# Rotation and attention in one stage, scores first in a cycle, values stationary and turned probabilities moving

## The chip, the core and the metric

The kernel runs on one core of one Trainium2 chip. The core's engines work side by side, each through its own queue in order, and meet at semaphores: PE (matrix products into the accumulation memory `ps`), DVE (vector operations), ACT (activations and copies), POOL (GpSimd, a second vector engine, which works on SBUF here) and SP (issues transfers). The metric is the device time of one execution in microseconds (us); several are taken and the median counts. One further execution is recorded by the profiler, and all times of single instructions come from that one.

## The reference, cut to what matters

The model takes 32 images of 3 x 96 x 96, cuts each into 36 patches of 768 numbers, maps them to 256 channels, and puts two class tokens ahead: 38 tokens an image (`T`), 1216 in all. A recurrent cell with eight heads runs over the tokens, then comes causal attention with rotary positions (16 heads of 16 channels, image by image), then a layer of eight experts of which each token takes two. The change touches the attention:

```python
q = (x @ wq).reshape(B, S, HEADS, HEAD_DIM).transpose(0, 2, 1, 3)   # k, v alike
q = q * cos + _rotate_half(q) * sin                                  # k alike
scores = jnp.einsum('bhqd,bhkd->bhqk', q, k) * scale
scores = jnp.where(causal, -jnp.inf, scores)
attn = jax.nn.softmax(scores, axis=-1)
out = jnp.einsum('bhqk,bhkd->bhqd', attn, v)
out = out.transpose(0, 2, 1, 3).reshape(B, S, EMBED)
return out @ wo
```

## The kernel before, in words

The program is a sequence of stages, each with one instruction stream for each engine: a front stage, the scan of the recurrent cell over 38 steps, the cell's output, rotation, attention (with the output projection and the router's logits), router, experts. A stage ends when all engines have come to its end. All arithmetic around the change is in float32. Loops are unrolled in Python or run on the engine (`Fori`, two turns in its body); the order on an engine is the order in which the code is written, and the waits (`wait_ge`) are written by hand.

*Rotation* (`rotary_stage`, L875). The normalised tokens lie as channels by tokens in `xnT`. Eight cells (four chunks of 304 tokens by two halves of the channels) each take four products (L893): queries and keys, and both with the channels of a head's halves exchanged. DVE multiplies them by the cosine and sine tables into `t1` and `t2` (L910), POOL adds the two (L920) into `qr` and `kr`. `t1`, `t2` and the four banks of `ps` are double-buffered by the cell's parity.

*Attention* (`attention_stage`, L925). The work goes over 16 pairs of images; each image of a pair has 64 rows (`SLOT`) of the 128 partitions. POOL prepares a pair (L981): a copy of the queries (L984), four products of the keys with a mask of heads (L989), so that one product gives the scores of eight heads, and a copy of the tokens for the values (L994); buffers alternate with the pair's parity, and it waits for the scores and the values two pairs back. In cycle c the engines work on different pairs, which `has(c, loop, lag)` tells: lag 0 is pair c, lag 1 is pair c-1, lag 2 pair c-2.

- PE, in this order: transposes of the results of pair c-2 (L1008), transposes of the probabilities of pair c-1 (L1015), scores of pair c (L1025), values of pair c (L1034), and the product of probabilities and values of pair c-1 (L1043). In that product the turned probabilities are stationary (64 columns) and the values move (32 columns, two heads); the 16 products of a pair go through the 64 columns of one image and then of the other.
- DVE: sum and inverse of the exponentials of pair c-1 (L1143, L1145), then mask, maximum and subtraction for pair c (L1152, L1156, L1158), then the results of pair c-1 times the inverse sums (L1164), 256 elements out of `ps`.
- ACT: results of pair c-2 into `attnT` (L1093), turned probabilities of pair c-1 out of `ps` (L1097), values of pair c into blocks with zeros (L1108), exponential of pair c (L1114).

After the last pair, PE waits for `at_out` and starts the output projection (L1055). The two stages, the double buffers' waits and the order on the engines can be read in full here:

## Time and profile before

| | us |
|---|---|
| median of three runs | 803.74 (802.19 to 804.1) |
| the profiled execution | 797.72 |
| its span, from first to last instruction | 795.9 |

Of the span, PE is busy 636.2 us, POOL 370.8, DVE 359.9 and ACT 300.2. The span is the stretch between the first and the last recorded instruction; the execution's own time is 1.8 us longer. The profiled execution was 6.0 us faster than the median of the timed ones. In the 40 slices of the page (each 19.9 us; a digit is a share in tenths) rotation and attention lie in slices 19 to 26:

```profile
PE   4988758877888788459858888814999999999990
DVE  2567745555666556362456767374111111111114
ACT  1344435544555555560025454531222222222220
POOL 3577558878999899002476653001222222222210
PEclk9999978989999999688979999965999999999996
```

PEclk is the TensorE clock that was granted. It has two levels, 1.2 and 2.4 GHz, and the digits are means over a slice in tenths of the higher one.

### The profile page before, as it was taken

Reading aid. Unit: us, or ns where it says so; the run is one execution under the profiler, and the core shown is the slowest. Engines: PE = TensorE matmul, PEld = TensorE weight load, DVE = VectorE, ACT = ScalarE, POOL = GpSimd, SP = SyncE. Lnnn points to the kernel's source line nnn. Section 1 sums busy time; section 2 is a strip of 40 time slices with the busy share of each in tenths; the row PEclk is TensorE's granted clock in tenths of the full one; section 3 lists DMA queues with packets and bytes.
Section 4 is the critical chain, followed back from the end, with each engine's and each line's share of the span. In section 5 each row is a group of like instructions: output and inputs, shape, how many; then the busy total and the mean of one; then the engine's idle time right before and its main releaser. Section 6 shows DMA issues by size and latency. Waiting matters only on the chain. (4 is left out here: it accounts for less than half of the span.)

```text
span 795.9 us, 13260 instructions
## 1 busy us (share of the span) xinstructions
PE 636.2 (80%) x4600; PEld 402.7 (51%) x4601; DVE 359.9 (45%) x735; ACT 300.2 (38%) x641; POOL 370.8 (47%) x350
## 2 busy tenths in 40 slices
PE   4988758877888788459858888814999999999990
PEld 3654423333333333236647677712666666666660
DVE  2567745555666556362456767374111111111114
ACT  1344435544555555560025454531222222222220
POOL 3577558878999899002476653001222222222210
PEclk9999978989999999688979999965999999999996
DMA  8256359999999994490000000082000000001106
GB/s 315 90 149 163 94 142 224 220 213 217 236 227 224 213 224 101 156 417 31 1 17 2 0 0 0 0 322 82 27 31 26 29 28 25 27 29 28 27 2 198
DMA packets 47172, 90.64 MB, mean 114 GB/s; under 512 B 18005, under 2 KB 35446, under 8 KB 42136
## 3 DMA queue, kind: packets, MB, share of 16 engines
q1 hardware_dynamic: 43192, 82.85, 38.7%
q0 software_dynamic: 2496, 5.91, 2.4%
q10 hardware_dynamic: 1440, 1.31, 0.5%
q8 instruction: 26, 0.43, 0.2%
q14 instruction: 18, 0.15, 0.1%
HBM read 76.15 MB, written 13.50 MB: 113 GB/s over the span
## 5 line engine op out<-in xcount | busy, mean ns | idle before, releaser
L559 POOL TENSOR_TENSOR new_state<-beta,state 128x1024 f32<-128x1024 f32 x76 | 179.0, 2365 | 29.8 <-DMA beta<-beta_rows 16.8
L1453 PE MATMUL ps<-ueries_or_expert_weights,xT_tile 128*128 x416 | 130.6, 468 | 0.8 <-ACT xT_tile L1491 0.8
L605 DVE TENSOR_TENSOR new_state<-new_state,ps 128x1024 f32<-128x1024 f32 x76 | 92.8, 1221 | 82.7 <-PE ps L637 53.6
L566 ACT ACTIVATE state<-new_state 128x1024 f32<-128x1024 f32 x76 | 80.3, 1057 | 98.0 <-DVE new_state L605 98.0
L1364 POOL DMA_INDIRECT x_tile<-x_rows,token_and_pick_of_slot x26 | 26.9, 1034 | 162.6 <-PE ps L1431 106.3
L1453 PEld LDWEIGHTS ps<-ueries_or_expert_weights,xT_tile 128*128 128x128 f32 x416 | 78.6, 194 | 41.4 <-issue 3.9
L1524 DVE TENSOR_TENSOR hidden<-ps,gate 128x352 f32<-128x352 f32 x52 | 27.3, 524 | 134.0 <-ACT gate L1508 134.0
L637 PE MATMUL ps<-delta,keys_turned 32*128 32x256 f32 x608 | 57.4, 445 | 30.5 <-DVE delta L600 30.1
L1466 PE MATMUL ps<-expert_wd,hiddenT 128*128 (+1 forms) x312 | 76.8, 388 | 1.0 <-ACT hiddenT L1501 1.0
L1466 PEld LDWEIGHTS ps<-expert_wd,hiddenT 128*128 128x128 f32 (+1 forms) x312 | 55.1, 189 | 15.5 <-issue 9.9
L1422 POOL DMA_INDIRECT y_rows<-y_tile,token_and_pick_of_slot x26 | 26.3, 1012 | 76.8 <-DVE y_tile L1530 76.8
L637 PEld LDWEIGHTS ps<-delta,keys_turned 32*128 32x128 f32 x608 | 27.1, 193 | 67.2 <-issue 67.2
L1508 ACT ACTIVATE gate<-ps 128x352 f32<-128x352 f32 x52 | 24.1, 463 | 91.2 <-PE ps L1453 91.2
L619 PE MATMUL ps<-state,ueries_or_expert_weights 128*32 128x256 f32 x608 | 51.7, 414 | 0.0
L627 PE MATMUL ps<-state,ueries_or_expert_weights 128*32 128x256 f32 x608 | 50.0, 402 | 1.8 <-ACT state L566 1.2
L989 POOL TENSOR_TENSOR k_masked<-tanh_squares_or_q_k_rot,head_mask_t 128x304 f32<-128x304 f32 x64 | 50.8, 823 | 0.0
L1499 ACT ACTIVATE hiddenT<-ps 128x640 f32<-128x640 f32 x26 | 18.3, 704 | 73.0 <-PE ps L1444 73.0
L920 POOL TENSOR_TENSOR tanh_squares_or_q_k_rot<-rope_cos,rope_sin 128x304 f32<-128x304 f32 x16 | 13.0, 832 | 66.8 <-DVE rope_sin L910 66.8
L202 PE MATMUL ps<-tok_w,ueries_or_expert_weights 128*128 128x256 f32 x120 | 30.6, 410 | 7.0 <-DMA tok_w<-in_tok_W 7.0
L1108 ACT ACTIVATE v_blocks<-ps 64x256 f32<-64x256 f32 x32 | 12.1, 378 | 63.4 <-PE ps L1034 63.2
L1530 DVE COPY y_tile<-ps 128x256 f32<-128x256 f32 x26 | 11.0, 424 | 54.1 <-PE ps L1466 54.1
L600 DVE TENSOR_TENSOR delta<-ps,same_head 128x256 f32<-128x256 f32 x76 | 31.8, 418 | 8.0 <-PE ps L619 7.6
(215 smaller groups left out, 1029.7 us busy)
## 6 DMA issues: line engine op xcount, KB each, us to landing
beta<-beta_rows SPq DMA_DIRECT2D x38, 1024.0 KB, 14.8
expert_wd<-in_wd SPq DMA_DIRECT2D x1, 6144.0 KB, 18.9
ueries_or_expert_weights<-in_wg SPq DMA_DIRECT2D x8, 704.0 KB
ueries_or_expert_weights<-in_wu SPq DMA_DIRECT2D x8, 704.0 KB
beta_rows<-betas SPq DMA_DIRECT2D x40, 128.0 KB, 2.3
ueries_or_expert_weights<-in_xT SPq DMA_DIRECT2D x10, 384.0 KB, 4.7
y_picks<-y_rows SPq DMA_DIRECT2D x10, 256.0 KB, 4.9
v_rows<-v_parts SPq DMA_DIRECT2D x10, 192.0 KB, 2.0
```

Of the source, the lines that this page charges most:

```text
L202: mm = pe.matmul(ps[:, XW + i % 2, 0:E], x[:, i % RING, c, :], w[:, c, :], start=(c == 0), stop=(c == DC - 1))
L559: pool.tensor_tensor(Tb[a][:], beta[t % AHEAD][:, HALF * W * a:HALF * W * (a + 1)], S[a][:], ALU.mult).then_inc(t_ready[a], 1)
L566: act.activation(S[a][:], Tb[a][:], ACT.Tanh).then_inc(s_ready[a], 1)
L600: dve.tensor_tensor(blocks(D[a][:]), blocks(ps[:, R + a, 0:W]), mask[:].rearrange("q (h i) -> q h i", i=1).broadcast_to([P, NH_CELL, NCELL ...
L605: dve.tensor_tensor(tb, tb, ps[:, U:U + HALF, W * a:W * a + W], ALU.subtract).then_inc(a_ready[a], 1)
L619: mm = pe.matmul(ps[32 * b:32 * b + 32, R + a, 0:W], columns(kbd, t, HALF * a + b), S[a][:, W * b:W * b + W], start=False, stop=True)
L627: mm = pe.matmul(ps[32 * b:32 * b + 32, O, W * a:W * a + W], columns(qbd, t, HALF * a + b), S[a][:, W * b:W * b + W], start=True, stop=True)
L637: mm = pe.matmul(ps[:, U + b, W * a:W * a + W], kts[rows, t % 2, a, :], D[a][rows, :], start=True, stop=True)
L989: mul = pool.tensor_tensor(km[:, s, c, k], keys.broadcast_to([P, HG, T]), mask.broadcast_to([P, HG, T]), ALU.mult)
L1453: mm = pe.matmul(ps[:, bank + k, 0:HALF], xT[:, s, i * P:(i + 1) * P], w[:, ds(e, 1), i, k * HALF:(k + 1) * HALF].rearrange("q a n -> q (a ...
L1466: mm = pe.matmul(ps[:, Y, 0:E], hT[0:w, 1 - s, j, :], wd[0:w, ds(e, 1), j, :].rearrange("q a n -> q (a n)"), start=(j == 0), stop=(j == FULL))
L1524: dve.tensor_tensor(h[:, s, k * HALF:(k + 1) * HALF], ps[:, U + k, 0:HALF], g[:, s, k * HALF:(k + 1) * HALF], ALU.mult).then_inc(h_ready, 1)
```

## The change

It does six things.

1. `rotary_stage` is taken into `attention_stage`: one instruction stream for each engine does both. `t1` now lies in the memory of the scores and `t2` in that of the turned probabilities, so DVE's first mask and ACT's first exponential wait for the last rotary sum (`r_ready`).
2. The fills with zeros (two on DVE, two on POOL) and SP's thirteen loads of router constants stand at the start of the joint stage, ahead of the rotation. ACT does an exponential on one column there, so that the table is loaded.
3. POOL prepares pair 0 behind the sum of the fourth cell (`FIRST_PREPARED = 3`), which completes the first half of the tokens. Pair 1 follows the last sum.
4. On PE, scores of pair c come first in cycle c, then transposes of probabilities of pair c-2, then values of pair c-1, then the product of probabilities and values of pair c-2.
5. The exponentials are normalised before they are turned: DVE multiplies 128 x 608 exponentials in SBUF by the inverse sums (new L1149) in place of 128 x 256 results out of `ps`.
6. In the product the blocks of values are stationary (32 columns) and the turned probabilities move (64 columns); each result lands on 32 partitions, `32*(h % 4)`, as channels by tokens. The transposes of the results and the tile `attn` are gone.

The core of the diff (declarations, the moved rotary code on PE and DVE, which is the same, and the renamed semaphores are cut):

```diff
-    with Mem(nc, "rotary") as m:
-        t1, t2 = m.sb("rope_cos", [P, 2, 2, NW]), m.sb("rope_sin", [P, 2, 2, NW])
...
+    FIRST_PREPARED = 3
+        t1 = sc[:].rearrange("q s h t -> q (s h t)").rearrange("q (s k n) -> q s k n", s=2, k=2)
+        t2 = pt[:].rearrange("q s h n -> q (s h n)")[:, 0:4 * NW].rearrange("q (s k n) -> q s k n", s=2, k=2)
...
-            ring(pool, prepare)
+            for j in range(len(cells)):
+                rotated(j)
+                if j == FIRST_PREPARED:
+                    pool.wait_ge(c_in, 64)
+                    pool.wait_ge(emptied, 2)
+                    pool.wait_ge(r_ready, 2 * j + 2)
+                    prepare(0, 0, True)
+            pool.wait_ge(r_ready, 2 * len(cells))
+            prepare(1, 1, True)
+            with pool.Fori(1, PAIRS // 2) as i:
+                for s in range(2):
+                    prepare(2 * i + s, s, False)
...
             def cycle(c, s, loop):
-                if has(c, loop, 2):
-                    pe.wait_ge(at_ready, c - 1)
...
-                    for e in range(EC):
-                        mm = pe.transpose(ps[:, AT, e * P:(e + 1) * P], at[:, s, e * P:(e + 1) * P], ident[:])
-                    mm.then_inc(at_done, 1)
-                if has(c, loop, 1):
-                    pe.wait_ge(p_ready, c)
...
+                if has(c, loop, 2):
+                    pe.wait_ge(n_ready, c - 1)
+                    if loop or c > 2:
+                        pe.wait_ge(pt_out, c - 2)
+                    for h in range(HEADS // 2):
+                        mm = pe.transpose(ps[:, PT + h // 4, (h % 4) * P:(h % 4 + 1) * P],
+                                          pr[:, s, 2 * h:2 * h + 2, :].rearrange("q h k -> q (h k)"), ident[:])
+                    mm.then_inc(pt_done, 1)
+                if has(c, loop, 1):
+                    pe.wait_ge(x_ready, c)
...
+                if has(c, loop, 2):
+                    pe.wait_ge(pt_out, c - 1)
+                    if loop or c > 2:
+                        pe.wait_ge(at_out, c - 2)
                     for k in range(2):
                         for h in range(HEADS // 2):
-                            mm = pe.matmul(ps[SLOT * k:SLOT * k + SLOT, PV, 32 * h:32 * h + 32],
-                                           pt[:, 1 - s, h, SLOT * k:SLOT * k + SLOT],
-                                           v2[:, 1 - s, k, h].rearrange("q a e -> q (a e)"), start=True, stop=True)
+                            at = (h // 4 * 2 + k) * SLOT
+                            mm = pe.matmul(ps[32 * (h % 4):32 * (h % 4) + 32, PV, at:at + SLOT],
+                                           v2[:, s, k, h].rearrange("q a e -> q (a e)"),
+                                           pt[:, s, h, SLOT * k:SLOT * k + SLOT], start=True, stop=True)
                     mm.then_inc(pv_done, 1)
...
+            act.activation(first_exp[:], ident[:, 0:1], ACT.Exp)
+            act.wait_ge(r_ready, 2 * len(cells))
...
             dve.wait_ge(c_in, 64)
+            dve.wait_ge(r_ready, 2 * len(cells))
...
                 if has(c, loop, 1):
-                    dve.wait_ge(pv_done, c)
+                    dve.wait_ge(p_ready, c)
+                    dve.tensor_reduce(sm[:, 1 - s], pr[:, 1 - s, :, 0:T], AX.X, ALU.add).then_inc(sum_ready, 1)
+                    dve.wait_ge(sum_ready, c)
+                    dve.reciprocal(ri[:, 1 - s], sm[:, 1 - s]).then_inc(ri_ready, 1)
                     dve.wait_ge(ri_ready, c)
-                    if loop or c > 2:
-                        dve.wait_ge(at_done, c - 2)
-                    dve.tensor_tensor(at[:, 1 - s].rearrange("q (h e) -> q h e", e=DH),
-                                      ps[:, PV, 0:E].rearrange("q (h e) -> q h e", e=DH),
-                                      per_head(ri, 1 - s, DH), ALU.mult).then_inc(at_ready, 1)
+                    dve.tensor_tensor(pr[:, 1 - s, :, 0:T], pr[:, 1 - s, :, 0:T], per_head(ri, 1 - s, T), ALU.mult
+                                      ).then_inc(n_ready, 1)
```

ACT's cycle becomes: turned probabilities of pair c-2, values of pair c-1, exponential of pair c, results of pair c-2.

What stands on PE in one turn of the steady loop, first before and then now (names: `ident` is the unit matrix of a transpose, `attn` the results, `probs` the probabilities, `probs_t` the turned ones, `v_blocks` the values):

```order
L1008 MATMUL ps<-ident,attn 128x128 x2
L1015 MATMUL ps<-ident,probs 128x128 x8
L1019 REGISTER_ALU
L1025 MATMUL ps<-k_masked,q_pair 64x304 x4
L1034 MATMUL ps<-wv_t,xn_pair 64x128 x8
L1043 MATMUL ps<-v_blocks,probs_t 64x32 x16
```

```order
L985 MATMUL ps<-k_masked,q_pair 64x304 x4
L989 REGISTER_ALU
L991 REGISTER_ALU
L993 MATMUL ps<-ident,probs 128x128 x8
L1005 MATMUL ps<-wv_t,xn_pair 64x128 x8
L1015 MATMUL ps<-probs_t,v_blocks 32x64 x16
```

The scores have moved from behind the transposes to the head of the turn, the first transposes are gone, and the last product writes 32 rows by 64 columns in place of 64 by 32.

What stands on DVE in one turn of the steady loop, before and now:

```order
L1152 TENSOR_TENSOR scores<-ps,causal_t 128x304 x2
L1156 TENSOR_REDUCE max<-scores 128x16
L1158 TENSOR_TENSOR scores<-scores,max 128x608
L1164 TENSOR_TENSOR attn<-ps,inv_sum 128x256
L1143 TENSOR_REDUCE sum<-probs 128x16
L1145 RECIPROCAL inv_sum<-sum 128x16
```

```order
L1136 TENSOR_TENSOR scores<-ps,causal_t 128x304 x2
L1140 TENSOR_REDUCE max<-scores 128x16
L1142 TENSOR_TENSOR scores<-scores,max 128x608
L1145 TENSOR_REDUCE sum<-probs 128x16
L1147 RECIPROCAL inv_sum<-sum 128x16
L1149 TENSOR_TENSOR probs<-probs,inv_sum 128x16x38
```

The operation on 256 elements of `ps` has gone, and one on 16 x 38 elements of SBUF stands behind the inverse.

What stands on POOL from the rotation to the second pair, now (before, the sixteen sums of L920 are followed by the end of their stage, two fills, and the two pairs' preparations):

```order
L924 MEMSET xn_pair 128x512
L925 MEMSET q_pair 128x512
L932 TENSOR_TENSOR tanh_squares_or_q_k_rot<-scores,probs_t 128x304 x8
L938 COPY q_pair<-tanh_squares_or_q_k_rot 128x4x38
L943 TENSOR_TENSOR k_masked<-tanh_squares_or_q_k_rot,head_mask_t 128x304 x4
L948 COPY xn_pair<-xnT 128x4x38
L932 TENSOR_TENSOR tanh_squares_or_q_k_rot<-scores,probs_t 128x304 x8
```

The first pair's preparation has moved between the fourth and the fifth cell's sums (`scores` and `probs_t` are here the memory that `t1` and `t2` use).

## Rows read from the trace of the kernel before

**Rows 1.** Windows: busy us (instructions) of PE, PEld, DVE, ACT, POOL; clock, DMA share, GB/s.

```profile
359.70:394.90 35.20, 35.12 (x128) 25.77 (x128) 11.31 (x28) 0.00 (x0) 11.35 (x14) 0.93 0.01 2
394.90:417.50 22.60, 11.86 (x101) 8.60 (x100) 12.16 (x19) 5.71 (x10) 16.38 (x28) 0.77 0.08 14
417.50:487.73 70.23, 61.09 (x794) 50.85 (x793) 48.50 (x85) 35.42 (x72) 45.34 (x72) 1.00 0.00 1
```

**Rows 2.** Timeline, one period: start us, us, engine, line, out<-in [idle before<-releaser].

```profile
416.47 1.09 PE L1015 MATMUL ps<-ident,probs 128*128 128x128 f32 x8
...
417.27 0.25 DVE L1145 RECIPROCAL inv_sum<-sum 128x16 f32<-128x16 f32 x1
...
417.49 1.24 PE L1025 MATMUL ps<-k_masked,q_pair 128*64 128x304 f32 x8
417.60 1.02 ACT L1097 ACTIVATE probs_t<-ps 128x1024 f32<-128x1024 f32 x1 [0.53 <-PE ps L1015]
...
418.79 0.86 DVE L1152 TENSOR_TENSOR scores<-ps,causal_t 128x304 f32<-128x304 f32 x2 [1.26 <-PE ps L1025]
...
419.44 1.79 PE L1043 MATMUL ps<-v_blocks,probs_t 128*64 128x32 f32 x32
...
419.68 0.79 DVE L1156 TENSOR_REDUCE max<-scores 128x16 f32<-128x608 f32 x1
420.50 0.79 DVE L1158 TENSOR_TENSOR scores<-scores,max 128x608 f32<-128x608 f32 x1
421.27 0.42 DVE L1164 TENSOR_TENSOR attn<-ps,inv_sum 128x256 f32<-128x256 f32 x1
421.32 0.71 ACT L1114 ACTIVATE probs<-scores 128x608 f32<-128x608 f32 x1 [0.90 <-DVE scores L1158]
...
422.06 0.79 DVE L1143 TENSOR_REDUCE sum<-probs 128x16 f32<-128x608 f32 x1 [0.37 <-ACT probs L1114]
...
422.23 0.46 ACT L1093 ACTIVATE attnT<-ps 128x80 f32<-128x80 f32 x2 [0.19 <-PE ps L1008]
```

**Rows 3.** Waits, twelve periods: waiter <- awaited, us in total, times, longest us.

```profile
POOL q_pair L984 <- PE ps L1025: 24.9, 12, 2.5
DVE scores L1152 <- PE ps L1025: 15.1, 12, 1.3
```

**Rows 4.** Groups by line, twelve periods: busy us, mean ns | idle us before, releaser.

```profile
L1158 DVE TENSOR_TENSOR scores<-scores,max 128x608 f32<-128x608 f32 x12 | 11.9, 991 | 0.4
...
L984 POOL COPY q_pair<-tanh_squares_or_q_k_rot 128x152 f32 x12 | 3.8, 314 | 24.9 <-PE ps L1025 24.9
```

**Rows 5.** Single lines, whole span: duration ns min/median/max, first and last start us.

```profile
L1158 DVE TENSOR_TENSOR scores<-scores,max x16: 791/792/1331, 406.8 to 496.4; 128x608 f32<-128x608 f32 x16
...
L989 POOL TENSOR_TENSOR k_masked<-tanh_squares_or_q_k_rot,head_mask_t x64: 687/695/1325, 399.9 to 486.4; 128x304 f32<-128x304 f32 x64
```

**Rows 6.** Timeline: rotation and start of attention.

```profile
366.76 0.47 DVE L910 TENSOR_TENSOR rope_cos<-ps,cos_t 128x304 f32<-128x304 f32 x1 [8.84 <-PE ps L893]
...
384.06 1.63 POOL L920 TENSOR_TENSOR tanh_squares_or_q_k_rot<-rope_cos,rope_sin 128x304 f32<-128x304 f32 x2 [2.48 <-DVE rope_sin L910]
...
394.12 1.19 PE L893 MATMUL ps<-xnT,wk_perm_t 128*128 128x304 f32 x4
...
396.34 1.62 POOL L920 TENSOR_TENSOR tanh_squares_or_q_k_rot<-rope_cos,rope_sin 128x304 f32<-128x304 f32 x2 [2.48 <-DVE rope_sin L910]
...
399.86 2.65 POOL L989 TENSOR_TENSOR k_masked<-tanh_squares_or_q_k_rot,head_mask_t 128x304 f32<-128x304 f32 x4
...
402.65 2.30 PE L1025 MATMUL ps<-k_masked,q_pair 128*64 128x304 f32 x8 [7.35 <-POOL k_masked L989]
...
409.22 1.94 PE L1015 MATMUL ps<-ident,probs 128*128 128x128 f32 x8 [2.88 <-ACT probs L1114]
```

**Rows 7.** Timeline: one group of the scan's product.

```profile
251.55 0.64 PE L619 MATMUL ps<-state,ueries_or_expert_weights 128*32 128x256 f32 x8
```

**Rows 8.** Timeline: the first output projection.

```profile
503.56 1.99 PE L1055 MATMUL ps<-wo_t,attnT 128*128 128x256 f32 x8 [0.53 <-ACT attnT L1093]
```

168 lines of the change are left out of this document (68 added, 100 removed).

## The prediction

> **What bounds the kernel now.** I read the stages first [rows 1]: the rotation, the start of attention, and twelve periods of its steady part. These twelve take 70.23 us, 5.85 us a pair of images, and no engine is full: PE is busy 61.09 us, DVE 48.50, POOL 45.34, ACT 35.42. The start takes 22.60 us at a mean granted clock of 0.77.
>
> Then one period in order of time [rows 2]. The reader should see a closed ring: scores (1.24), mask and maximum and subtraction on DVE (0.86, 0.79, 0.79), exponential on ACT (0.71), transposes of the same pair (1.09), and only behind them, on PE's in-order queue, the next scores. With handoffs of 0.03 to 0.06 that is 5.6 us. The values product (1.79) and the sums stand beside this ring. The waits say the same [rows 3]: DVE waits 15.1 us for scores, POOL 24.9 us, 2.1 us a pair, for scores that free its buffers. Nobody waits long for POOL's keys. So a pair costs the latency of a ring, not the load of an engine.
>
> **The change, part by part.**
>
> *The ring is cut.* Scores of pair c now stand ahead of the transposes of pair c-2, so they need no exponential of pair c-1. Two things are left that can set a period P: DVE's own work, and the path from a finished normalisation through PE to the next scores.
>
> *DVE.* Per pair it keeps 0.86 + 0.79 + 0.79 + 0.79 + 0.25 = 3.48 us, loses the product with the inverse sum on 256 elements (0.42) and gains one on 608 elements in SBUF with a broadcast operand. That is the shape and the operands of the subtraction, 0.79 alone [rows 2]: 4.27, with handoffs 4.37 us.
>
> *Its collisions with POOL.* The subtraction takes 0.79 to 1.33 us, 0.99 in the mean of the twelve periods, and one of POOL's masked keys 0.69 to 1.33 [rows 4, 5]: when the two meet, one stands still until the other is over. There will be two such DVE operations a pair, and POOL, now idle a third of the time, will seldom be. Bounds: never blocked 4.37, blocked as long as the worst row both times 4.37 + 2 x 0.54 = 5.45. At today's mean both times it is 4.37 + 2 x 0.20 = 4.77. POOL has a floor too: a copy of queries 0.31, four masked keys 2.65, a copy of the same size 0.31 make 3.27 us of its own work [rows 4, 6], and 1.33 - 0.69 = 0.64 for each DVE operation that blocks it, 4.55. I take 4.65: once both run without outer waits a blocked DVE operation starts as POOL's ends, and the DVE work between two such operations (0.79 + 0.25, and 0.86 + 0.79) is a little under two and three of POOL's 0.65 us steps, so each waits some 0.14 us.
>
> The Trainium skill ("SBUF — State Buffer", section "SBUF: two separate sides") calls this port pair an exclusive lock: a DVE operation with two SBUF inputs and a GpSimd operation that reads SBUF block each other for the whole instruction. The durations above agree. That speaks against this change, which replaces an operation on PSUM by one with two SBUF inputs. By the rule alone P would be the locked time of both engines, the 4.55 worked out above and 0.18 over DVE's own work; the sum below would then give 478.6 and a time of 778.7, inside the forecast's range.
>
> *PE.* From a finished normalisation: transposes until the copy starts 1.13, copy 1.02, handoff 0.06, values product X, scores 1.24 and handoff 0.06: 3.5 + X [rows 2]. The values of pair c-1 lie under the copy, and the 32 transposes of results (two a pair, and their wait for DVE) are gone. X has no row: 32 instructions with 32 stationary columns and 64 moving ones, over four column groups in turn. Now it is 64 and 32, one column group after the other, 1.79. The nearest row for four groups is the scan's product [rows 7]: eight instructions of 256 moving columns in four groups take 0.64 us, so 32 of a quarter of the columns would take as long. Bounds: 0.64, and, if nothing overlaps and the moving columns set it, twice the 1.79, 3.58. I take 0.85, a third over the lower bound because there are four times as many weight loads in it, and near that bound because the scan's row has the same stationary shape. The path is then 4.35. P is the largest of the three: 4.65.
>
> The Trainium skill ("TensorE: Matmul & The Clock Gate", section "Part 3: Packing small matmuls — row/col tiling") speaks against that: weight loads overlap running matmuls only when the row group differs, and here all use the same 128 rows. By it every instruction would pay its own load, which leads to a time like that of the second rival below. The scan's row, whose eight instructions use the same 128 rows too, does not agree.
>
> *ACT* keeps its work, 35.42 / 12 = 2.95 us a pair [rows 1], under P; its first table load moves ahead of the pairs, under the rotation. SP's thirteen loads of router constants are issued at the stage's start instead of behind the rotation; nothing reads them before the last pair, and hardly a transfer runs there (DMA share 0.01 [rows 1]). The two fills on DVE now lie in its first 8.84 us of idle time [rows 6], POOL's two in its own, and cost nothing.
>
> *The start.* POOL's preparation of pair 0 (3.27) falls into its 2.48 us wait behind the fourth cell [rows 6] and delays the next sum by 0.8, which the next wait absorbs. Rotary matmuls end at 395.3, so scores of pair 0 come some 7 us earlier than the 402.65 of now. But keys of pair 1 wait for the last rotary sum (396.34 + 1.62 = 397.96), then 0.31 + 2.65 and about 0.6 of blocking: 401.5. PE has been idle for 5 us and, as now after its 7.35 us [rows 6], I take it to be at the lower of its two levels (1.2 GHz, where scores take 2.30 and transposes 1.94; at 2.4 GHz they take 1.24 and 1.09 [rows 2]): scores of pair 1 last to 403.8. DVE then needs 2.50 (mask to subtraction) and 1.87 (sum, inverse, normalisation): 408.2. Then transposes at 1.2 GHz until the copy starts 1.98, copy and handoffs 1.1, values about 1.2 (between 0.85 and twice that), scores and handoff 1.3: the mask of pair 3 starts at 413.9. That the clock is back by then is a choice: now the stretch from 417.5 on, 15 us behind the first scores, is at 1.00 [rows 1].
>
> *The end.* From pair 3 to pair 15 are 12 periods, a 13th carries the last subtraction and the 15th normalisation, then 1.87 for the 16th, and 1.13 + 1.02 + 0.06 + 0.85 + 0.04 + 0.46 + 0.05 = 3.6 until the output projection starts: 413.9 + 13 P + 5.5 = 419.4 + 13 P. With 4.65 that is 479.9 against 503.56 now [rows 8], 23.7 us earlier. Everything behind it depends on it alone and moves with it.
>
> The profiled execution took 797.72 us (span 795.9 and 1.8 around it), so 774.0. It lay 6.0 us under the median 803.74 of the timed runs; I carry that distance along: 803.74 - 23.7 = 780.
>
> **The rivals.**
>
> *1. The lock costs its full price.* Both operations meet a fresh POOL operation in every period, P = 5.45: 419.4 + 70.9 = 490.3, 13.3 earlier, 790.5. For it: the mean of 0.99 means that four in ten subtractions are blocked already. Against: POOL would then be idle 0.9 us a period and could not meet every one.
>
> *2. The values product does not overlap.* X between 1.79 and 3.58, middle 2.7, P = 6.2: 419.4 + 80.6, and 1.9 us more in each of the first and the last product, 503.8: no change, 804; its far end, 3.58, would be slower. Against it is the scan's row.
>
> *3. Slower: the clock does not come back.* Place: PE from pair 1 on. The start has an idle hole of 5 us and the pairs behind it depend on half-clock matmuls, with holes between them. At half clock the path is 1.98 + 1.02 + 0.06 + 1.7 + 2.36 = 7.1, which gives 511.7, 8 us later: 812. It decides as soon as P exceeds (503.56 - 419.4) / 13 = 6.47. Against it: now PE comes back from a longer hole (7.35 us) and then holds 1.00 with 13% idle [rows 1]; by the sum above it will be idle about as much.
>
> That the change does not do what it says I leave aside: the order above shows scores ahead of transposes on PE, and the normalisation behind the subtraction on DVE.
>
> **How the numbers follow.** Forecast 72% (P from 4.37 to 4.9, 776 to 783.5), rival 1 14%, rival 2 8%, rival 3 3%, and 3% for more gain than the forecast's own end. The measurement tells 0.3%, 2.4 us, from no change. Faster: 72 + 14 + 3 of rival 2 + 3 = 92%; same 3% and slower 2% of rival 2, with rival 3 slower 5%. The range takes in the forecast, rival 1 and some 3 us on the fast side for the distance between profile and timed runs: 773 to 793.
>
> **What would show it.** In the profile of the changed kernel: a steady period of 4.4 to 4.9 us; DVE busy over 90% in it, with no wait for scores above 0.3; subtraction and normalisation each at 0.8 to 1.1 mean; the 32 value instructions within 0.65 to 1.1 us; POOL's wait for scores gone, at most 0.5 left for values; the first scores by 396, the second at 401 to 402; the output projection at 476 to 484. I am wrong if the period is above 5, which the durations on DVE (lock) or on PE (values product, clock) will place, or if the start past 413.9 is late by more than 3 us.

## The result and the profile after

| | before | changed | ratio, 95% interval |
|---|---|---|---|
| first runs, median us | 803.69 (802.19 to 804.1, 4 runs) | 772.28 (770.62 to 774.56, 4 runs) | 0.9614 [0.9586, 0.9642] |
| the profiled execution, us | 797.72 | 774.56 | |
| its span, us | 795.9 | 772.8 | |

The change makes the kernel 31.4 us faster. The forecast was 23.7 us, 780.0 with a range from 773 to 793; the measured time lies 0.7 us below that range. The direction and the main mechanism, the cut ring, came as forecast; the size did not.

The windows of the changed kernel, with the columns of [rows 1] (busy us and instructions of PE, PEld, DVE, ACT, POOL; clock, DMA share, GB/s): the rotation, the start, and twelve periods from the mask of pair 3 to that of pair 15.

```profile
365.20:400.40 35.20, 35.17 (x128) 25.66 (x128) 13.99 (x30) 1.48 (x2) 15.45 (x22) 0.93 0.05 9
400.40:417.87 17.47, 10.43 (x105) 6.56 (x104) 12.83 (x22) 5.12 (x10) 14.44 (x23) 0.80 0.01 2
417.87:470.57 52.70, 47.67 (x768) 32.69 (x768) 50.77 (x86) 35.31 (x72) 44.41 (x70) 1.00 0.00 0
```

Twelve periods now take 52.70 us in place of 70.23, 4.39 us a pair in place of 5.85. DVE is busy 96% of them; before, it was 69%. PE follows with 90%.

One period in order of time, to be set beside [rows 2] (start, us, engine, line, operation, and in brackets the idle time before it with its releaser):

```profile
425.80 0.95 DVE L1149 TENSOR_TENSOR probs<-probs,inv_sum 128x608 f32<-128x608 f32 x1
...
426.68 0.84 DVE L1136 TENSOR_TENSOR scores<-ps,causal_t 128x304 f32<-128x304 f32 x2
...
426.81 1.10 PE L993 MATMUL ps<-ident,probs 128*128 128x128 f32 x8 [0.38 <-DVE probs L1149]
427.56 0.79 DVE L1140 TENSOR_REDUCE max<-scores 128x16 f32<-128x608 f32 x1
...
427.84 1.09 PE L1005 MATMUL ps<-wv_t,xn_pair 128*64 128x128 f32 x16
427.95 1.02 ACT L1062 ACTIVATE probs_t<-ps 128x1024 f32<-128x1024 f32 x1 [1.41 <-PE ps L993]
428.38 0.89 DVE L1142 TENSOR_TENSOR scores<-scores,max 128x608 f32<-128x608 f32 x1
...
429.02 0.65 PE L1015 MATMUL ps<-probs_t,v_blocks 128*32 128x64 f32 x32
...
429.19 0.77 DVE L1145 TENSOR_REDUCE sum<-probs 128x16 f32<-128x608 f32 x1
...
429.83 1.24 PE L985 MATMUL ps<-k_masked,q_pair 128*64 128x304 f32 x8
430.00 0.25 DVE L1147 RECIPROCAL inv_sum<-sum 128x16 f32<-128x16 f32 x1
430.29 0.79 DVE L1149 TENSOR_TENSOR probs<-probs,inv_sum 128x608 f32<-128x608 f32 x1
...
431.20 0.86 DVE L1136 TENSOR_TENSOR scores<-ps,causal_t 128x304 f32<-128x304 f32 x2
```

The reader should follow DVE's rows: up to the scaling of 430.29 each starts within 0.1 us of the end of the one before it. The ring of [rows 2] is open: the scores (429.83) run while DVE is still at the pair before. Follow PE too: from the end of a scaling (426.75) over the turn (426.81), the copy (427.95), the product (429.02) and the scores to 431.07 it needs 4.3 us. The next mask starts at 431.20, 0.13 us behind the end of these scores and 0.12 behind the end of the scaling (431.08), where the mask of 426.68 had started 0.07 ahead of its scaling's recorded end. So this mask waited for the scores, by some 0.2 us. Of the twelve masks five wait so, by 0.1 to 0.2 us each, together 0.7 us; the others start as DVE comes to them. PE and DVE are level to about 0.2 us.

The groups by line of the same twelve periods (busy us, mean ns | idle before, releaser) and two of their waits (in total, times, longest):

```profile
L943 POOL TENSOR_TENSOR k_masked<-tanh_squares_or_q_k_rot,head_mask_t 128x304 f32<-128x304 f32 x47 | 38.3, 843 | 0.0
...
L1149 DVE TENSOR_TENSOR probs<-probs,inv_sum 128x608 f32<-128x608 f32 x13 | 11.0, 846 | 0.5
L1136 DVE TENSOR_TENSOR scores<-ps,causal_t 128x304 f32<-128x304 f32 x25 | 10.7, 464 | 0.3
...
L1142 DVE TENSOR_TENSOR scores<-scores,max 128x608 f32<-128x608 f32 x12 | 10.2, 851 | 0.4
```

```profile
POOL xn_pair L948 <- PE ps L1005: 6.1, 12, 0.5
...
PE ps L993 <- DVE probs L1149: 3.5, 11, 0.4
```

The mask additions, which waited 15.1 us for scores [rows 3], have 0.3 us of recorded idle time in all. POOL's 24.9 us of waiting for scores are gone; it waits 0.5 us a period for the values instead, and PE's turns wait 0.3 for the scaling. The subtraction costs 851 ns in place of 991 [rows 4], and the new scaling 846: with an undisturbed 0.79 each, what POOL takes from DVE is 0.12 us a period.

The start, beside [rows 6], and the end, beside [rows 8]:

```profile
400.51 1.25 PE L985 MATMUL ps<-k_masked,q_pair 128*64 128x304 f32 x8
...
406.88 2.29 PE L985 MATMUL ps<-k_masked,q_pair 128*64 128x304 f32 x8 [5.12 <-POOL k_masked L943]
...
409.21 0.86 DVE L1136 TENSOR_TENSOR scores<-ps,causal_t 128x304 f32<-128x304 f32 x2 [2.98 <-PE ps L985]
...
413.58 1.09 PE L993 MATMUL ps<-ident,probs 128*128 128x128 f32 x8 [1.56 <-DVE probs L1149]
```

```profile
477.72 1.09 PE L993 MATMUL ps<-ident,probs 128*128 128x128 f32 x8
...
481.14 1.13 PE L1027 MATMUL ps<-wo_t,attnT 128*128 128x256 f32 x4 [0.56 <-ACT attnT L1087]
```

In this profile the rotation starts at 365.2, 5.4 us later than before (359.8), with the same code ahead of it. From there to the first output projection the stretch is 481.1 - 365.2 = 115.9 us, against 503.6 - 359.8 = 143.8: 27.9 us less. What follows the output projection's start takes 291.7 us, against 292.3.

### The profile page after: what moved, and what is told of

Its sections match the earlier page's. It is cut to its first block and busy times, and to the rows that moved or that the text cites. A ratio compares the mean times of both kernels' runs of the same rounds, so it can differ in the third digit from the quotient of the medians.

```text
span 772.8 us, 13151 instructions
## 1 busy us (share of the span) xinstructions
PE 618.8 (80%) x4568; PEld 380.7 (49%) x4569; DVE 363.5 (47%) x735; ACT 300.4 (39%) x642; POOL 372.0 (48%) x350
## 5 line engine op out<-in xcount | busy, mean ns | idle before, releaser
L202 PEld LDWEIGHTS ps<-tok_w,ueries_or_expert_weights 128*128 128x128 f32 x120 | 25.9, 218 | 13.8 <-issue 9.8
L627 PEld LDWEIGHTS ps<-state,ueries_or_expert_weights 128*32 128x32 f32 x608 | 17.0, 113 | 25.3 <-ACT o_buf L580 13.8
```

The source lines that it names most:

```text
L202: mm = pe.matmul(ps[:, XW + i % 2, 0:E], x[:, i % RING, c, :], w[:, c, :], start=(c == 0), stop=(c == DC - 1))
L627: mm = pe.matmul(ps[32 * b:32 * b + 32, O, W * a:W * a + W], columns(qbd, t, HALF * a + b), S[a][:, W * b:W * b + W], start=True, stop=True)
```

## The experiments

For each kernel the profile gives two numbers that do not depend on the stages ahead of the change. The stretch runs from the first rotary product to the first output projection. The period is the time from the mask of pair 3 to that of pair 15, over 12.

| kernel | stretch us | period us | median us (runs) |
|---|---|---|---|
| before | 143.8 | 5.86 | 803.69 (4) |
| before again | 146.3 | 5.86 | 803.82 (12) |
| changed | 115.9 | 4.39 | 772.28 (4) |
| changed again | 116.1 | 4.39 | 773.03 (6) |
| turns first | 169.8 | 8.24 | 826.71 (4) |
| two stages | 120.7 | 4.38 | 778.04 (4) |
| old product | 126.4 | 5.03 | 786.09 (4) |
| keys repeated | 132.3 | 5.55 | 789.52 (4) |
| fewer keys | 115.4 | 4.35 | 773.10 (6) |
| bias | 111.1 | 4.13 | 768.46 (6) |
| halves | 115.6 | 4.39 | 773.56 (4) |
| halves and fewer keys | 114.9 | 4.33 | 776.47 (1) |
| second pair early | 113.4 | 4.39 | 771.80 (6) |
| bias, halves, second pair early | 107.9 | 4.11 | 766.75 (6) |

Over the fourteen profiles the rotation starts anywhere from 359.1 to 368.6 us, with the same code ahead of it. That is why the stretch tells more than one profile's whole time.

### Both kernels again

No edit; the same two programs, profiled and timed once more.

> The kernel before, unchanged, for a second profile of it. The miss of the prediction is the gain of 31.4 us by the medians against 23.7 forecast, while the two profiles show the stretch from the first rotary product to the first output projection 27.8 us shorter and the stages ahead of it 5.4 us longer in the changed kernel. Theory: the stages ahead vary by some us from one execution to the next, whatever the kernel, and the first profile of the kernel before had a short one (first rotary product at 359.8). Then this profile shows the first rotary product at 362 to 367, the stretch from there to the first output projection again 143.8 within 0.5, and a time of 802 to 804. Rival: the stages ahead are fixed by the kernel and the front is at 359.8 again; then the 6 us between profile and timed runs lie behind it.

> The changed kernel, unchanged, for a second profile and more timed runs. Theory (stages ahead vary by execution): time 770 to 775, stretch from first rotary product to first output projection 115.9 within 0.5, start of the rotation anywhere from 359 to 366, and the time moves with that start one to one. Rival (the change itself moves the stages ahead): start of the rotation within 1 us of 365.2.

Measured: 803.82 (ratio 1.0005 [0.9977, 1.0033]) and 773.03 (0.9621 [0.9576, 0.9665]). For the changed kernel the theory held: the stretch repeats to 0.15 us, and the rotation starts at 362.5, 2.7 us earlier, in a profile that is 2.9 us shorter. For the kernel before it missed: the rotation starts at 359.96, as the rival had it, and the stretch is 2.5 us longer. The place is the start of attention: the first three masks begin at 405.26, 414.90 and 421.19, where the first profile has 405.06, 413.17 and 418.79, with the rotation 0.2 us later; from there on both have the period of 5.86. It begins with the first subtraction, which meets POOL's masked keys. In the first profile it took 1.33 us, the longest of [rows 5]; here it takes 2.90, until POOL is through with its keys and the copy behind them:

```profile
406.31 2.65 POOL L989 TENSOR_TENSOR k_masked<-tanh_squares_or_q_k_rot,head_mask_t 128x304 f32<-128x304 f32 x4
...
406.97 2.90 DVE L1158 TENSOR_TENSOR scores<-scores,max 128x608 f32<-128x608 f32 x1
```

So the first transposes wait 4.12 us for their exponential, 2.88 in [rows 6], and 1.2 of the 2.5 us are lost. Most of the rest comes behind it, with PE at the lower clock for longer. The window from 394.90 to the third mask takes 23.89 us at a granted clock of 0.79 in the first profile, and in the second:

```profile
394.90:421.20 26.30, 14.31 (x115) 10.52 (x115) 13.69 (x20) 6.72 (x11) 15.85 (x28) 0.74 0.07 13
```

Why POOL kept DVE out for so much longer in one of two executions of the same code, the runs do not show. The profile on which the prediction rests showed the kernel before at the shorter of two starts. Over the two pairs of profiles the stretch falls by 27.9 and 30.2 us.

### Turns first: the ring put back

```diff
             def cycle(c, s, loop):
+                if has(c, loop, 2):          # turns of pair c-2 ahead of the scores
+                    ...
                 if has(c, loop, 0):          # scores of pair c
                     ...
-                if has(c, loop, 2):          # turns of pair c-2
-                    ...
```

> The changed kernel with one part undone: on PE the transposes of probabilities stand ahead of the scores again (scores second in a cycle). Theory (a ring of latencies bound the kernel before, and the order on PE cut it): DVE waits after each normalisation for transposes and scores, about 1.0 + 1.24 + 0.1 = 2.4 us, so the period goes from 4.39 to 6.7 to 6.8 us and the time by 14 x 2.4 = 33 us to about 805. Rival (a period is the load of DVE and POOL, and the order on PE is secondary): period up to 4.8, time below 779.

Measured: 826.71 us, ratio 1.0308 [1.0236, 1.0381]: slower than the kernel before. The windows and two waits of its twelve steady periods, and one period's rows:

```profile
419.42:518.32 98.90, 64.32 (x773) 45.64 (x770) 53.13 (x85) 35.21 (x72) 47.87 (x67) 0.78 0.00 0
```

```profile
DVE scores L1136 <- PE ps L993: 47.9, 13, 4.5
...
PE ps L983 <- DVE probs L1149: 34.6, 12, 3.6
```

```profile
440.67 1.96 PE L983 MATMUL ps<-ident,probs 128*128 128x128 f32 x8 [3.45 <-DVE probs L1149]
...
442.56 2.30 PE L993 MATMUL ps<-k_masked,q_pair 128*64 128x304 f32 x8
```

With the turns ahead, the scores wait for the scaling and DVE waits for the scores: the ring is closed again, now with the scaling in it. That was expected. The extra length was not: PE stands still about 3 us in each period, and the granted clock of the stretch is 0.78. In the period shown turns and scores take 1.96 and 2.30 us, against 1.10 and 1.24 in the changed kernel; in the mean of the twelve periods they take 1.52 and 2.04, together 1.2 us more than there. That is most of the 1.5 us between the expected and the measured period; DVE's subtraction and scaling, 945 and 892 ns here against 851 and 846, add 0.14. The place of the scores is the part of the change that pays: without it the other edits lose 23 us against before, since the scaling then stands in the ring too.

### Two stages: the rotation taken out again

```diff
+            rotary_stage(nc, ps, xnT, qr, kr, (wq, wk, wq_perm, wk_perm), cos, sin, rotary_in)
             attention_stage(...)     # pair 0 prepared at its start, as before
```

The moved code is cut here; the fills and the loads of the joint stage come behind the rotation with it.

> The changed kernel with another part undone: the rotation is a stage of its own again, and pair 0 is prepared behind it. Theory (the joint stage is worth the start alone): second scores some 4 to 6 us later, period unchanged at 4.39, time 776 to 779. Rival (the joint stage is worth a large part of the gain, by the clock at the start): mask of pair 3 over 10 us later, time above 782.

Measured: 778.04 us, 0.9676 [0.9618, 0.9734], in the theory's range, and a stretch 4.6 to 4.8 us longer than with one stage. The period is the same, 4.38. The first two scores show the place:

```profile
407.16 2.30 PE L1020 MATMUL ps<-k_masked,q_pair 128*64 128x304 f32 x8 [7.35 <-POOL k_masked L993]
...
410.56 2.29 PE L1020 MATMUL ps<-k_masked,q_pair 128*64 128x304 f32 x8 [1.11 <-DVE scores L1153]
```

With the rotation at 364.4 the first scores come 42.8 us behind it, 7.5 us later than with one stage (400.51 - 365.23 = 35.3); but there the second scores wait 5.12 us for POOL, so that only some 5 us of it arrive. Of the change's 31 us the joint stage is worth about 5, and the reordered cycle with its new product the rest.

### Old product: the turned probabilities stationary

```diff
-                            mm = pe.matmul(ps[32 * (h % 4):32 * (h % 4) + 32, PV, at:at + SLOT],
-                                           v2[:, s, k, h].rearrange("q a e -> q (a e)"),
-                                           pt[:, s, h, SLOT * k:SLOT * k + SLOT], start=True, stop=True)
+                            mm = pe.matmul(ps[SLOT * k:SLOT * k + SLOT, PV, 32 * h:32 * h + 32],
+                                           pt[:, s, h, SLOT * k:SLOT * k + SLOT],
+                                           v2[:, s, k, h].rearrange("q a e -> q (a e)"), start=True, stop=True)
```

> The changed kernel with one part taken back: the values product has the turned probabilities stationary again (64 columns each) and the 32 columns of values moving; its result lies tokens by channels and is not turned, so what is written to the attention output is not what the reference wants. Theory (TensorE and VectorE are both close to the bound: TensorE's turn to scores chain ends only about 0.1 us before VectorE is ready): the product goes from 0.65 back to about 1.8 us, TensorE becomes the bound, the period goes from 4.39 to 5.3 (3.5 and 1.79), and the time to about 784 to 787. Rival (VectorE alone sets the period and TensorE has room, since the product is not in VectorE's ring): period 4.4 to 4.6 and 772 to 775.

Measured: 786.09 us (785.61 to 786.87), period 5.03. The time is the theory's, the period a little under its 5.3. Twelve periods, windows and groups:

```profile
417.52:477.93 60.41, 59.34 (x769) 47.18 (x770) 50.10 (x84) 35.43 (x72) 46.20 (x69) 1.00 0.00 0
```

```profile
L1135 DVE TENSOR_TENSOR scores<-ps,causal_t 128x304 f32<-128x304 f32 x24 | 10.3, 469 | 8.8 <-PE ps L985 8.8
...
L1148 DVE TENSOR_TENSOR probs<-probs,inv_sum 128x608 f32<-128x608 f32 x12 | 9.5, 793 | 0.4
L1141 DVE TENSOR_TENSOR scores<-scores,max 128x608 f32<-128x608 f32 x12 | 9.5, 792 | 0.4
```

PE is busy 98% and DVE waits for scores again. So PE did stand close behind DVE, and the turned product (0.65 us for 32 instructions in place of 1.79) is worth 13 us of the time. The path of 3.5 us and the product, 5.3, was too long by 0.26: where PE never stops, the trace has the first of the next scores among the last instructions of the product.

### Keys repeated: more work on POOL

```diff
                     pool.wait_ge(s_done, p - 1)
+                    pool.wait_ge(k_ready, p)
...
-                    for k in range(2):
+                    for k in (2, 0, 1):
...
-                        mul = pool.tensor_tensor(km[:, s, c, k], keys.broadcast_to([P, HG, T]),
+                        mul = pool.tensor_tensor(spare[c] if k == 2 else km[:, s, c, k], keys.broadcast_to([P, HG, T]),
```

The added wait is one of POOL for its own keys of the pair before, nothing of another engine.

> The changed kernel, GpSimd computes six masked key products of 128x304 for each pair instead of four; the two more repeat the first and third into tiles that nothing reads, so the result stays. Theory (GpSimd and VectorE's operations with two SBUF inputs cannot run together: whichever is on holds the other back): GpSimd needs 6 times 0.64, two copies of 0.31 and one of 0.34, 4.8 in all, and is held back for about 0.8 by the two VectorE operations: period about 5.6 (5.2 to 5.9), time 788 to 793. Rival (they share with little loss, and the 0.84 us mean of a product has another cause): GpSimd's own 4.8 us sets the period, time 778 to 780. No change (772) if GpSimd had 1.3 us of room.

Measured: 789.52 us (786.78 to 791.67), period 5.55, both in the theory's ranges. The window and two groups of twelve periods:

```profile
419.82:486.43 66.61, 47.35 (x769) 33.28 (x770) 55.61 (x84) 35.23 (x72) 66.05 (x95) 1.00 0.00 0
```

```profile
L1144 DVE TENSOR_TENSOR scores<-scores,max 128x608 f32<-128x608 f32 x12 | 14.4, 1204 | 0.4
...
L950 POOL COPY xn_pair<-xnT 128x152 f32 x12 | 10.4, 871 | 0.0
```

POOL is busy 66.05 of 66.61 us. The subtraction stands behind a masked key (1204 ns in place of 792), and POOL's copy of the tokens behind the scaling (871 ns in place of 0.31 us). In the changed kernel the copy of the tokens waits 0.5 us for the values in each period, so POOL's products follow DVE's scaling at a distance that hardly changes. The trace shows two places that mostly alternate: either the subtraction meets the end of a masked key (0.88 to 0.90 us) or the scaling does (0.84 to 0.95). Together they cost DVE only 0.12 us a period. Where POOL has no wait for another engine left, DVE's two operations lose 0.46 us, and POOL's own time becomes the period.

The Trainium skill ("SBUF — State Buffer", section "SBUF: two separate sides") states that the second of two such operations is blocked until the first is over. The 1204 and 871 ns here agree with that, as do the rows of the kernel before.

### Fewer keys, and the halves of the copy

Fewer keys:

```diff
-                    for k in range(2):
+                    for k in range(2 if first else 1):
```

> The changed kernel, from the third pair on GpSimd computes the masked keys of a pair's first image only, two products in place of four; the second image's scores use the keys of an earlier pair, so the result is another. Theory (what is left of GpSimd's price is the 0.06 us by which VectorE's subtraction and scaling are longer than their 0.79): the period falls from 4.39 to 4.25 to 4.30, the time by about 1.5 to 770 to 771.5. Rival 1 (GpSimd's keys still end last in the ring and VectorE's waits only hide it): period 4.1 or less, time 768 or less. Rival 2 (TensorE's chain is the bound and VectorE's gain is lost in a wait): no change, 772 to 773.

Halves:

```diff
                     for h in range(HEADS // 2):
                         mm = pe.transpose(...)
+                        if h == HEADS // 4 - 1:
+                            mm.then_inc(pt_half, 1)
...
-                    act.activation(pt[:, s]..., ps[:, PT:PT + 2, :]..., ACT.Copy).then_inc(pt_out, 1)
+                    act.activation(pt[:, s, 0:HEADS // 4]..., ps[:, PT], ACT.Copy)      # waits for pt_half
+                    act.wait_ge(pt_done, c - 1)
+                    act.activation(pt[:, s, HEADS // 4:]..., ps[:, PT + 1], ACT.Copy).then_inc(pt_out, 1)
```

> The changed kernel with ScalarE's copy of the turned probabilities in two halves, the first of which starts when half of the turns are done; nothing else. Theory (the period of 4.39 comes from a ring over two periods: VectorE's six operations of one pair, 4.30, and the path from the end of the scaling over turn, copy, values product and scores to the next mask addition, 4.4 to 4.5; half of their sum is 4.35 to 4.40): the path gets about 0.4 shorter, the period falls to VectorE's own 4.30 to 4.35, the time by 0.5 to 1.2 to 771.5 to 772.2. Rival (VectorE's operations alone set the period, whatever the path): 4.38 to 4.40, no change, 772.3 to 773.

Both together:

> The halves of the copy and the fewer masked keys together (from the third pair on only the first image's keys are computed, so the result is another). Theory (VectorE alone sets the period; with the halves TensorE's scores come before VectorE asks for them, with fewer keys the subtraction and the scaling are back at 0.79): the mask addition waits for nothing and the period is the sum of VectorE's own operations, 4.27 to 4.31, against 4.35 with fewer keys alone and 4.39 with the halves alone. Rival (the 4.35 of fewer keys is VectorE's own): 4.34 to 4.36.

Measured: 773.10, 773.56 and (one run) 776.47 us. None of the three times differs from the changed kernel's by more than they scatter; the periods do: 4.35, 4.39 and 4.33. The subtraction, the scaling and the idle time ahead of the mask additions, first with fewer keys, then with the halves, then with both (with the halves, alone or not, that idle time is 0.0):

```profile
L1149 DVE TENSOR_TENSOR probs<-probs,inv_sum 128x608 f32<-128x608 f32 x13 | 10.7, 824 | 0.4
L1136 DVE TENSOR_TENSOR scores<-ps,causal_t 128x304 f32<-128x304 f32 x25 | 10.7, 465 | 0.8 <-PE ps L985 0.2
L1142 DVE TENSOR_TENSOR scores<-scores,max 128x608 f32<-128x608 f32 x12 | 9.5, 793 | 0.4
```

```profile
L1153 DVE TENSOR_TENSOR probs<-probs,inv_sum 128x608 f32<-128x608 f32 x13 | 11.2, 860 | 0.5
L1146 DVE TENSOR_TENSOR scores<-scores,max 128x608 f32<-128x608 f32 x12 | 10.8, 896 | 0.4
```

```profile
L1153 DVE TENSOR_TENSOR probs<-probs,inv_sum 128x608 f32<-128x608 f32 x13 | 11.5, 882 | 0.4
...
L1146 DVE TENSOR_TENSOR scores<-scores,max 128x608 f32<-128x608 f32 x12 | 9.5, 792 | 0.4
```

Neither theory held as it was put. With fewer keys DVE's operations do get shorter, by 0.08, and half of that is lost in waits for scores (0.8 us of idle time in twelve periods, against 0.3): the period fell by 0.04, not 0.09 to 0.14. With the halves that wait is gone, as expected, but the subtraction becomes longer by 0.045 and eats the gain: no change, as the rival had it, though for another reason. With both the period is 4.33, between the two forecasts, since POOL's products now fall into the scaling (882) and leave the subtraction alone (792). The period of VectorE without either disturbance stands in the changed kernel's own trace: from the mask of 466.34 to that of 470.57, where both operations take 0.79, it is 4.23. The 4.33 less the 0.09 of the scaling gives the same within 0.02. So two things fill the 0.16 us from there to 4.39, POOL's lock (0.12) and the waits for scores (0.7 us in twelve periods), and each edit that takes from one gives to the other or moves the place where POOL meets DVE. What sets that place to within 0.05 us stays open.

### Bias, second pair early, and both

Bias:

```diff
-                    dve.tensor_reduce(mx[:, s], sc[:, s], AX.X, ALU.max).then_inc(mx_ready, 1)
+                    dve.tensor_reduce(mx[:, s, 0:1], sc[:, s].rearrange("q h t -> q (h t)"), AX.X, ALU.max).then_inc(mx_ready, 1)
...
-                    dve.tensor_tensor(sc[:, s], sc[:, s], per_head(mx, s, T), ALU.subtract).then_inc(sub_ready, 1)
+                    dve.tensor_scalar(mx[:, s, 1:2], mx[:, s, 0:1], -float(DH) ** -0.5, None, ALU.mult).then_inc(sub_ready, 1)
...
-                    act.activation(pr[:, s, :, 0:T], sc[:, s], ACT.Exp, scale=float(DH) ** -0.5).then_inc(p_ready, 1)
+                    act.activation(pr[:, s, :, 0:T], sc[:, s], ACT.Exp, scale=float(DH) ** -0.5,
+                                   bias=mx[:, s, 1:2]).then_inc(p_ready, 1)
```

> The changed kernel with VectorE's subtraction taken out: one maximum over all of a token's heads is taken instead of one per head, multiplied by minus the scale (one operation of 128x1), and given to the exponential as its bias; the softmax is the same in value. Theory (VectorE sets the period and TensorE is next, with 4.0 us busy of 4.39): VectorE has about 3.7 us of work, the period falls to TensorE's 4.0 to 4.15, and the time by 13 times 0.24 to 0.39 to 767 to 769.5. Rival (the ring through turn, values and GpSimd's keys sets the period whatever VectorE does): 4.3 to 4.4, 771 to 772.5.

Second pair early:

```diff
                     prepare(0, 0, True)
+                if j == FIRST_PREPARED + 2:
+                    prepare(1, 1, True)
             pool.wait_ge(r_ready, 2 * len(cells))
-            prepare(1, 1, True)
```

> The changed kernel with GpSimd preparing the second pair after the sixth rotated cell, where it waits 2.5 us between two cells, instead of after the last. Theory (the second pair's scores wait for GpSimd alone, 5.1 us): its scores start when the first mask addition is done, its mask addition comes 2 to 2.8 us earlier, and the time falls to 769.5 to 771. Rival (the last rotary sums come later by what the preparation takes on GpSimd, and TensorE's clock comes back later by as much): no change, 772 to 773.5.

These two and the halves:

> The changed kernel with three edits together: the maximum over all heads as the exponential's bias, the copy of the turned probabilities in two halves, and the second pair prepared after the sixth rotated cell. Theory (TensorE's own work of 4.0 us is then the bound, and the half copy takes the rest of the wait between turn and product away): period 3.95 to 4.05, 13 times 0.34 to 0.44 less, and 2 to 2.8 at the start: 763.5 to 766.5. Rival (the period stays at the 4.13 that the bias alone gave, since GpSimd's products hold the scaling back, and the start is given back): 767 to 769.

Measured, bias: 768.46 us, 0.9555 [0.9513, 0.9597], period 4.13, as the theory had it. Taking 0.7 us off DVE (0.85 out, 0.15 in) shortens the period by 0.27 and no more, because PE comes next:

```profile
415.81:465.33 49.52, 47.26 (x769) 32.68 (x770) 44.78 (x85) 36.50 (x74) 43.96 (x71) 1.00 0.00 1
```

PE is busy 95% there, DVE 90%. Second pair early: the stretch is 2.6 us shorter, in the theory's range, and the second mask starts 3.3 us behind the first in place of 5.9. The time, 771.80 (769.29 to 773.32), is 0.8 us above that range; with single runs 4 us apart, the medians do not settle a step of 2 us, and the stretch does.

All three edits: 766.75 us (764.89 to 768.71), 0.9530 [0.9495, 0.9565], the fastest version here, some 6 us under the changed kernel. It lies just above the theory's 763.5 to 766.5 and under the rival's 767 to 769, and each had one half right: the start gained 2.4 us over the bias alone (the mask of pair 3 stands 49.3 us behind the rotation in place of 51.7), but the period stayed at 4.11 where 3.95 to 4.05 was expected. One row of it:

```profile
441.55 1.27 DVE L1155 TENSOR_TENSOR probs<-probs,inv_sum 128x608 f32<-128x608 f32 x1
```

The scaling is held back by POOL here (the next one, at 445.61, takes 0.79 again), at 1038 ns in the mean of twelve; in this version PE's turns wait for it. What DVE gained by losing the subtraction, POOL takes part of at the scaling.

## Why the prediction was off, step by step

**What held.** That a pair cost the latency of a ring and that the scores' new place cuts it: the waits of [rows 3] are gone, and with the turns ahead of the scores again the kernel takes 826.71 us. The bounds are the ones named, DVE and PE, though PE stands closer than the 0.3 us of the forecast. The new product near the scan's row [rows 7], with four groups of columns side by side. The start up to the first scaling: with the rotation 5.4 us later in this profile, second scores at 406.9 (predicted 401.5 + 5.4) and the end of the first scaling at 413.5 (408.2 + 5.4).

**What failed, term by term.** The stretch was predicted 23.7 us shorter and is 27.9 shorter in the first pair of profiles.

1. *The period, 4.65; measured 4.39.* This is the term that carries most: 13 x 0.26 = 3.4 us. DVE's own 4.27 stood: 0.86 + 0.79 + 0.79 + 0.78 + 0.25 + 0.79 = 4.26 in the period from 466.34, which takes 4.23. The handoffs of 0.10 did not stand: recorded durations overlap by as much as the gaps between them. And POOL's collisions cost 0.12, not 0.28; waits for scores, which the prediction had at nothing, cost 0.05. The step that failed is that POOL and DVE run "without outer waits", so that "each waits some 0.14 us" (the two gaps of 0.26 and 0.30 us that this leaves were halved there without a reason). POOL does wait: its chain is started in every period by the values product, which follows the turns, which follow the scaling; so it meets DVE at one of two places, both cheap. That this wait is what makes them cheap is argued from the trace and from keys repeated, which changes POOL's work as well; no run takes the wait away alone. The floor of 4.55 for POOL had two full blocks in it; the masked keys' mean of 843 ns against 0.69 makes 0.6 in four, one block. In keys repeated the subtraction takes 1204 ns and POOL's work sets the period. That its 5.55 lies near the upper bound of 5.45 is chance: the bound has DVE losing 1.08 us a period, and there it loses 0.46.
2. *The values product, 0.85; measured 0.65.* Set a third over the lower bound, and it lies on it. It bears little on the period, where PE and DVE are level, and it is in the start and in the end. The old product puts its worth at 13 us.
3. *The start, mask of pair 3 at 413.9 + 5.4 = 419.3; measured 417.87, 1.4 us earlier.* (The terms of that sum add up to 413.8.) The first turns were counted at half the clock (1.98); they took 1.09, and the product behind them 0.65 in place of 1.2. The clock was back one step before the choice made for it, and the mask of pair 3 then started as DVE came to it, 0.26 us behind the end of its scores (417.61).
4. *The end, 13 P + 5.5; measured 63.27 = 13 x 4.39 + 6.2: 0.7 us later.* The last turns (477.72) wait on PE behind the last values (475.95) and the product of the pair before, not for DVE, whose scaling had ended at 476.7. The sum had no PE queue in it.

Together 3.4 + 1.4 - 0.7 = 4.1, and 23.7 + 4.1 = 27.8.

**The distance between profile and timed runs.** The other 3.5 of the 31.4 us are not in the prediction's steps. It carried the 6.0 us between profile and median along as a constant, and that step failed too: the changed kernel's profile lies 2.3 us above its median. Profile against profile the gain is 797.72 - 774.56 = 23.2 us, close to the 23.7 by luck alone: a stretch 27.9 us shorter, and a rotation that happened to start 5.4 us later. The second profile of the kernel before shows that 2.5 us of such a distance can lie in the start of the attention itself, which varies in the kernel before (143.8 and 146.3), with how long POOL holds up the first subtraction and with the clock behind it, and hardly in the changed one (115.9 and 116.1). In the eight profiles whose start is the changed kernel's up to there, that subtraction takes 1.18 or 1.19 us. That this explains the rest is argued from two profiles of the kernel before; the remaining 1 us is within what the medians scatter.

**The rivals.** The lock at its full price: not there, and no steady period of any run has it; the nearest is keys repeated, with 0.46 of its 1.08 us. A single meeting can cost more than its worst row, though: 2.90 us in place of 0.79 in the second profile of the kernel before. The product without overlap: measured 0.65. The Trainium skill ("TensorE: Matmul & The Clock Gate", section "Part 3: Packing small matmuls — row/col tiling") lets weight loads overlap running products only when the row group differs; here all 32 use the same 128 rows and differ in the column group, and they take 0.65 us against 1.79 with one column group after the other. The measurement decides, and differs. The clock that does not come back: not here, but turns first shows that rival's mechanism, at 0.78 and 826.71 us.

**The range.** It left 7 us on the fast side, of which the terms used 4.1 and the distance 3.5. With the period's own lower bound of 4.37, 3.6 us below the value taken, and 3 us for the distance, there was nothing left for the start.

## What to carry to other kernels

When a change opens a ring, take the period from the fullest engine's own instructions without adding handoffs, and then ask whether the engine that could disturb it runs free or is started by that same engine once a period: if it is started, the collisions repeat at a few places, and a look at these places prices them better than an average. Ask of the next engine how far behind it is, since an edit to the first can gain only that distance (here 0.7 us of work removed gained 0.27). Measure a change between two marks that enclose it, and take the profile of the old kernel twice when the stretch begins with an idle TensorE and with VectorE and GpSimd meeting.

## What the runs showed of the hardware that was not expected

- Thirty-two small products of 64 moving columns, with 32 stationary columns each and the four column groups in turn, take 0.65 us; with 64 stationary and 32 moving columns, one column group after the other, the same 32 take 1.79. No run changes one of the two, the exchange of the operands or the order of the groups, without the other.
- In the second profile of the kernel before, one subtraction on DVE (0.79 us undisturbed) took 2.90 us: POOL ran its remaining masked keys and a copy, to 409.22, before it, and it ended 0.65 us behind them. The same instruction took 1.33 us in the first profile.
- With the turns first, PE waited about 3 us in each period of 8.24, its turns and scores ran at the lower of the two levels (1.2 GHz) in the period shown, and the mean granted clock of 99 us was 0.78. The changed kernel, with the same products and PE idle 10% of the time, held 1.00. Keys repeated held 1.00 too, with PE idle 29% of the time, 1.5 us a period. A ring that makes PE wait as in turns first costs more than the wait.
- The lock between DVE and POOL moves its cost from one engine to the other with the place in the period where they meet: with the old product DVE's two operations are undisturbed (792 and 793 ns) while POOL's masked keys still take 843 ns in the mean.
- Work ahead of the change, the same code in all kernels, ended between 359.1 and 368.6 us; no single profile's total can be read to better than a few microseconds.
